# A vision tower on eight cores: expert 2's output kept, second norm and router work reordered in steps 1 to 4

**Profile.** How to read it: one execution, slowest core, us unless ns; L and a number is a source line. 1 busy time by engine, 2 the same in 40 slices (tenths; PEclk the granted TensorE clock), 3 DMA queues, 4 the chain that set the end, 5 groups by cost and what they waited for, 6 DMA issues and landing times.

```text
span 195.0 us, 8989 instructions; the slowest of 8 cores (190.1 to 195.0 us)
## 1 busy us (share of the span) xinstructions
PE 170.6 (87%) x3952; PEld 138.1 (71%) x3952; DVE 137.4 (70%) x306; ACT 114.5 (59%) x245; POOL 112.8 (58%) x137
## 2 busy tenths in 40 slices
PE   7879996888789788899898879989998999998980
PEld 6779874667668666678676658867877878885670
DVE  0003777558346679688999869996997896999782
ACT  3012754745596678896676466846956966662120
POOL 8200355730222127685585758999987985963921
PEclk9979999999999999999999999999999999999997
DMA  7859930000000160121200182314341003010002
GB/s 154 238 164 277 314 138 3 5 5 0 3 0 3 40 125 7 54 67 49 57 3 7 32 246 63 87 34 129 78 151 35 3 7 87 5 32 5 3 3 61
DMA packets 7061, 13.54 MB, mean 69 GB/s; under 512 B 1256, under 2 KB 2800, under 8 KB 7024
## 3 DMA queue, kind: packets, MB, share of 16 engines
q1 hardware_dynamic: 6592, 12.09, 22.1%
q10 hardware_dynamic: 432, 0.88, 1.8%
HBM read 12.67 MB, written 0.30 MB: 67 GB/s over the span
## 4 chain that ended last, share of the span: by engine, by line
PE 55%; DVE 13%; POOL 9%; DMA 8%; issue 7%; ACT 4%; ACTq 1%; DVEq 0%; POOLq 0%
PE proj L324 23%; PE scb L468 6%; POOL maxdiag L1256 5%; DMA xpix<-in_pixels 5%; PE valb L500 4%; PE scb L456 4%; PE mxb L445 3%; DVE rowmax L963 3%; PE valb L488 3%; PE proj L396 3%; DMA gate_all<-gate_dram 3%; DVE rsum L976 2%; PE valb L324 2%; POOL h L1233 2%; ACT VP L765 2%
## 5 line engine op out<-in xcount | busy, mean ns | idle before, releaser
L1256 POOL TENSOR_TENSOR maxdiag<-rowmax,ct 128x288 bf16<-128x288 f32 x72 | 47.7, 683 | 53.3 <-DVE rowmax L963 52.9
L963 DVE TENSOR_REDUCE rowmax<-mxb 128x8 f32<-128x288 f32 x72 | 29.5, 452 | 14.4 <-PE mxb L445 14.0
L976 DVE RECIPROCAL rsum<-valb 128x144 f32<-128x144 f32 x35 | 36.7, 1050 | 3.4 <-PE valb L488 3.1
L774 ACT ACTIVATE probs<-scb 128x576 f32<-128x576 f32 x36 | 23.5, 652 | 26.2 <-PE scb L468 26.1
L324 PE MATMUL proj<-x_hi,w_hi 128*128 128x288 f32 x84 | 27.5, 328 | 3.0 <-DVE gated L1012 0.9
L1247 POOL TENSOR_TENSOR w_lo<-wx,w_hi 128x512 fp32r<-128x512 f32 x21 | 26.5, 1278 | 0.0
L954 DVE TENSOR_SCALAR KM<-kf,ct 128x288 bf16<-128x288 f32 x36 | 23.6, 695 | 4.1 <-ACT kf L712 3.2
L324 PE MATMUL proj<-x_lo,w_hi 128*128 128x288 f32 x84 | 24.8, 295 | 0.0
L468 PE MATMUL scb<-QM,kf 32*36 32x72 f32 x1152 | 24.6, 222 | 0.1
L324 PE MATMUL proj<-x_hi,w_lo 128*128 128x288 f32 x84 | 24.6, 293 | 0.0
L324 PEld LDWEIGHTS proj<-x_hi,w_hi 128*128 128x128 f32 x84 | 15.7, 187 | 9.1 <-issue 4.0
(11 more groups left out here) (164 smaller groups left out, 315.1 us busy)
## 6 DMA issues: line engine op xcount, KB each, us to landing
wx<-in_wqkv SPq DMA_DIRECT2D x15, 256.0 KB, 3.1
wx<-in_wqkv SPq DMA_DIRECT2D x3, 768.0 KB, 10.7
wo<-in_wout SPq DMA_DIRECT2D x8, 256.0 KB, 4.3
gate_all<-gate_dram SPq DMA_DIRECT2D x8, 144.0 KB, 3.5
w<-in_w_attn SPq DMA_DIRECT2D x2, 512.0 KB, 5.5
xpix<-in_pixels ACTq DMA_DIRECT2D x1, 432.0 KB, 9.5
tokw<-in_tok_W SPq DMA_DIRECT2D x1, 384.0 KB, 7.5
ct<-in_table SPq DMA_DIRECT2D x1, 375.0 KB, 9.4
```

The costliest lines, as they stand in the source:

```text
L774: act_f(probs[:, k % 2].rearrange("p c h t -> p c (h t)"), scb[:, :, 0:NH * T], ACT.Exp, scale=HD ** -0.5)\
L963: v.tensor_reduce(rowmax[:, k % 2, c], mxb[:, c, 0:NH * T].rearrange("p (h t) -> p h t", t=T), AX, ALU.max)\
L976: v.reciprocal(rsum[:, k % 2], (bank[2] if at_end else valb[k % 2])[:, HT:2 * HT]).then_inc(S["rsum_ready"], 1)
L1256: g_.tensor_tensor(maxdiag[:, k % 2, c], rowmax[:, k % 2, c].unsqueeze(2).to_broadcast([P, NH, T]), const("negdiag").unsqueeze(1).to_broad ...
```

**Old kernel.**

- median of 3 runs: 197.05 us (194.44 to 197.35)
- profiled execution: 197.1 us
- its span, slowest core (all cores 190.1 to 195.0): 195.0 us
- TensorE matmul busy: 170.6 us, 87%
- VectorE busy: 137.4 us, 70%
- ScalarE busy: 114.5 us, 59%
- GpSimd busy: 112.8 us, 58%
- matmul busy, 50 to 60, 60 to 70, 70 to 80 us: 8.37, 8.85, 7.82 us
- matmul busy, 100 to 110, 110 to 120 us: 8.71, 8.69 us
- GpSimd busy, 120 to 130, 130 to 140 us: 10.00, 9.89 us

**Task.**

```python
h = patches(x) @ W.T + b                       # 64 images x 36 tokens x 256
h = h + attention(layernorm(h))                # 16 heads of 16, rotary, softmax
y = layernorm(h)
r = relu(layernorm(y @ rW1.T + rb1) * ln_g + ln_b)
probs = softmax(r @ rW2.T + rb2)               # 8 experts
gates = top 2 of probs, divided by their sum, 0 elsewhere
out = sum over experts e of gates[e] * (attention_e(y) @ oW[e].T + ob[e])
h = h + out                                    # every expert sees every token
```

**Patch.**

- Expert 2's output is read from PSUM by ScalarE in step 4 into an SBUF buffer of its own, and VectorE multiplies it by its gate two pairs later; before, VectorE gated it straight from PSUM.
- At the second norm, ScalarE squares before it copies V and takes the root before it copies the turned V; TensorE sums the variance before it transposes V, and replicates ahead of the scores.
- Expert 1's second value projection, its transposes and expert 2's second value projection move to other places in step 1.
- The router's replication goes to a values bank and comes after step 3's key projection.
- Step 3's masked keys for step 4 are made by GpSimd.

```diff
+        second_out = xpix[:, 0:KC]
...
@@ def values(s, p) (TensorE)
+                if (s, p) == (2, 0):
+                    wait(("r_normed", 1))
@@ def attend(s, early, late) (TensorE)
+                    if (s, p) == (1, 0):
+                        replicate(1, 1)
                     scores(s, p)
@@ def items(s) (TensorE)
-                        1: [router_mean, lambda: project_qk(2, 1, 0, ("q_prep", 5)), lambda: project_qk(2, 1, 1, ("k_kept", 3)),
-                            lambda: project_v(1, 1, ("k_kept", 4))],
-                        2: [lambda: project_v(2, 0, ("q_prep", 6))],
-                        3: [lambda: project_v(2, 1, v_free(1, 1)), lambda: turn_v(2, 0), lambda: turn_v(2, 1)],
+                        1: [router_mean, lambda: project_qk(2, 1, 0, ("q_prep", 5)), lambda: project_qk(2, 1, 1, ("k_kept", 3))],
+                        2: [lambda: turn_v(1, 1), lambda: project_v(2, 0, ("q_prep", 6))],
+                        3: [lambda: turn_v(2, 0), lambda: turn_v(2, 1)],
...
-                free_1 = ("out_read", (s - 3) * UNITS + 2) if s > 2 else ("r_normed", 1)
+                free_1 = ("out_read", (s - 3) * UNITS + 2) if s > 2 else v_free(s, 1)
@@ def router_replicate()
-                wait(("rdiag_ready", 1), v_free(2, 1))
-                mm(bank[1][:, 0:TOK], ones[:], rdiag[:].rearrange("k t n -> k (t n)"), start=True, stop=True).then_inc(S["rrep_done"], 1)
+                wait(("rdiag_ready", 1), ("o_ready", 2 * PAIRS - 1))
+                mm(valb[0][:, 0:TOK], ones[:], rdiag[:].rearrange("k t n -> k (t n)"), start=True, stop=True).then_inc(S["rrep_done"], 1)
@@ TensorE's main order
             project_v(1, 0, ("q_prep", UNITS + 1))
+            variance(1, 1)
             turn_v(1, 0, ("k_kept", 1))
-            variance(1, 1)
             for s in range(1, STEPS):
                 early, late = {}, items(s)
                 if s == 1:
-                    early[0] = [lambda: replicate(1, 1)]
-                    early[2] = [router_variance, lambda: turn_v(1, 1), lambda: wait(("rvar_kept", 1))]
+                    early[2] = [lambda: project_v(1, 1, ("k_kept", 4)), router_variance, lambda: wait(("rvar_kept", 1))]
+                    early[3] = [lambda: project_v(2, 1, v_free(1, 1))]
...
                 if s == 2:
-                    late[0].insert(1, router_replicate)
+                    late[0].append(router_replicate)
@@ ScalarE
+            def keep_second_out(g):
+
+                act.wait_ge(S["out_done"], 2 * UNITS + g + 1)
+                act_f(second_out[:, g], proj[g][:, 0:TOK], ACT.Identity, bias=obias[:, 1, g:g + 1], scale=1.0).then_inc(S["out_read"], 1)
...
+                if s == 4:
+                    work[0] += [lambda: keep_second_out(0), lambda: keep_second_out(1)]
...
+            square(1, 1)
             keep_vt(1, 0)
-            square(1, 1)
-            copy_v(1, 0, (0,))
             root(1, 1)
             load_table(ACT.Exp)
+            copy_v(1, 0, (0,))
...
-                3: [lambda: split_w(3, 1), lambda: keep_vt(2, 1), lambda: split_w(3, 2), lambda: copy_v(2, 0), lambda: copy_v(2, 1)],
+                3: [lambda: keep_vt(2, 1), lambda: split_w(3, 1), lambda: split_w(3, 2), lambda: copy_v(2, 0), lambda: copy_v(2, 1)],
@@ VectorE
+            def gate_second():
+
+                dve.wait_ge(gate_loaded[1], 16)
+                for g in range(KC):
+                    dve.wait_ge(S["out_read"], UNITS + g + 1)
+                    v.tensor_tensor(gated[:, g], second_out[:, g], gate_all[:, 1], ALU.mult).then_inc(S["second_gated"], 1)
...
-                    if p == 0 and 3 < s < LAST:
+                    if p == 0 and 4 < s < LAST:
                         gate_out(s - 2, 0)
...
-                    if p == 0 and 3 < s < LAST:
+                    if p == 0 and 4 < s < LAST:
                         gate_out(s - 2, 1)
+                    if (s, p) == (4, 2):
+                        gate_second()
...
-                    if s < LAST and p < 3:
+                    if s < LAST and p < 3 and s != 3:
                         work[p].append(lambda p=p: prepare_k(s + 1, p - 1))
...
-                v.tensor_tensor(r[:], r[:], bank[1][:, 0:TOK], ALU.mult).then_inc(S["r_normed"], 1)
+                v.tensor_tensor(r[:], r[:], bank[6][:, 0:TOK], ALU.mult).then_inc(S["r_normed"], 1)
@@ GpSimd
+            def mask_k(s, k):
+
+                pool.wait_ge(S["k_kept"], (s - 1) * UNITS + k + 1)
+                for x in range(2):
+                    last = g_.tensor_tensor(KM[:, s % 2, k, x], kf[:, s % 2, k], const("xmask")[:, x:x + 1].to_broadcast([P, TOK]), ALU.mult)
+                last.then_inc(S["k_prep"], 1)
...
+                    if s == 3 and p in (1, 2):
+                        mask_k(s + 1, p - 1)
```

More of the change, by code:

```diff
@@ L187, in build @@
             "r_done r_ready rmean_done rcentered rsquared rvar_done rvar_kept root_step rdiag_ready rrep_done r_normed r_relu "
-            "logit_done gstep gexp top_ready gates_step gates_ready gtr_copied gate_stored first_gated last_sums half_kept half_gated half_added out_stored").split()}
+            "logit_done gstep gexp top_ready gates_step gates_ready gtr_copied gate_stored first_gated second_gated last_sums half_kept half_gated half_added out_stored").split()}
         TOK_GROUPS = ((0, 1), (1, 3), (3, FC))
@@ L1229, in add_out @@
                 for g in range(KC):
-                    pool.wait_ge(*((S["first_gated"], g + 1) if s == 1 else (S["out_read"], (s - 1) * UNITS + g + 1)))
+                    pool.wait_ge(*((S[("first_gated", "second_gated")[s - 1]], g + 1) if s < 3 else (S["out_read"], (s - 1) * UNITS + g + 1)))
                     if s == 2:
```

**Forecast.** From the second norm to mid step 4 the kernel was taken to run at TensorE's pace with small stalls; removing 1.1 + 1.2 + 0.4 + 0.7 + 0.5 + 0.6 = 4.5 us gave 192.6 us, range 189.8 to 195.6 us.

**Effect.** The edit saved 1.4% of the run time.

| | before | after |
|---|---|---|
| median, 20 runs each | 196.69 us | 193.57 us |
| ratio, 95% interval | | 0.9855 (0.9826 to 0.9883) |
| profiled execution, slowest core | 195.0 us | 191.5 us |
| all cores | 190.1 to 195.0 us | 187.5 to 191.5 us |

The change makes the kernel 3.1 us faster, less than 2% and less than the 4.1 us that 192.6 us would have been. On some executions one or both halves of the chip ran at a lower clock, or the time stood over 1.5% above the kernel's fastest; these are left out of every ratio.

What follows compares the result with a forecast made beforehand.

Steps and rivals of the forecast that it cites:

- The norm: At the second norm, TensorE's idle 0.83 and 0.55 us would largely go, as the reordered norm runs under other work: 1.1 us.
- V's projections: Expert 1's second value projection, placed after the next scores, would no longer wait for the kept keys: 1.2 us.
- The router's bank: Step 3's key projection would lose its 0.5 us wait for r but still wait for ScalarE's V copies: 0.4 us.
- The masks on GpSimd: In step 3, moving key masks off late VectorE would remove TensorE's wait for maxima, 0.7 us, and bring gates earlier.
- Expert 2's kept output: In step 4, idle ScalarE empties the bank behind the gates, 0.5 us; maxima no longer queue behind VectorE's wait, 0.6 us.
- The 0.6 us for maxima: In step 4, gain claimed because maxima would no longer queue behind VectorE's wait for the gates: 0.6 us.
- strongest counter-case: GpSimd and ScalarE run late with moved work, delaying maxima and split weights in steps 3 to 5; time about 197 us.

**Why the forecast came out right in range and too large in gain.**

The forecast was 192.6 us, a gain of 4.5 us summed from stalls of TensorE, with a range of 189.8 to 195.6 us and 0.56 on faster by over 2%. Measured were 193.57 against 196.69 us, ratio 0.9855. That is inside the band within 2%, to which the forecast had given 0.40. The main cause of the gain is the second norm and the V projections in step 1, together with gates that come in time. With the norm and V alone TensorE stood 2.1 us ahead of the kernel before at the start of step 4, of 3.4 us with the whole change; but it then waited 0.9 us in the mean for a bank behind the gates, and 1.45 us of lead were left at step 5's second pair. The router's new place and the masks on GpSimd took that wait away and brought the lead to 3.56 us. The main cause of the shortfall is expert 2's kept output: with it alone put back, TensorE reached step 5's second pair 0.74 us sooner than in the changed kernel.

Term by term, as leads of TensorE averaged over eight cores, each part added to those above it. Waits that nothing in the profile ends leave each number open by some 0.3 us:

- **The norm, forecast 1.1 us, measured 0.7.** Alone it brought 0.75 us at step 1's second pair, 0.71 us at step 4 and 0.45 us at step 5's second pair. The mechanism was right. What was missed is that ScalarE's copy of V, moved behind the root, now ends last: the query projection after it waits 0.57 us for that copy.
- **V's projections, forecast 1.2 us, measured 1.4.** Added to the norm they brought 1.39 us more at step 4. At step 5's second pair 1.0 us of it was left, as TensorE, now earlier, waited for gates that were not.
- **The router's bank, forecast 0.4 us, measured 0.45 at step 4, and 1.1 behind the gates.** With norm and V step 4 began 71.56 us after step 0's last pair, with the router added 71.11 us. ScalarE's copies of V remain a wait of 0.45 us, as foreseen. Not foreseen is what followed: the wait for the gated bank fell from 0.9 us in the mean on six cores to 0.35 us on four, and at step 5's second pair the router's part is 92.60 - 91.49 = 1.11 us.
- **The masks on GpSimd, forecast 0.7 us, measured 0.65 at step 4.** Putting them back alone set TensorE back by 0.65 us at step 4. With the output put back, so that the gates matter, the masks bring 91.49 - 90.49 = 1.0 us at step 5's second pair. The net hid two larger sides. VectorE's two masks had taken 3.2 us on all eight cores of the kernel before, because the second stood for 2.6 us while GpSimd worked. The view of the chain of the kernel before, 99 to 103 us, shows it, and GpSimd's timeline below shows its instructions:

```profile
99.20 0.16 DVE KM L954
99.36 2.63 issue
102.00 0.36 DVE KM L954
```

```profile
98.14 1.28 POOL L1247 TENSOR_TENSOR w_lo<-wx,w_hi 128x512 fp32r<-128x512 f32 x1
99.37 1.30 POOL L1256 TENSOR_TENSOR maxdiag<-rowmax,ct 128x288 bf16<-128x288 f32 x2
100.63 1.28 POOL L1237 TENSOR_TENSOR wo_lo<-wo,wo_hi 128x512 fp32r<-128x512 f32 x1
```

  The mask goes on 0.1 us after GpSimd's last instruction ends at 101.91. The same two masks take 0.65 us where GpSimd has nothing to do, and 1.39 us beside two spread maxima. VectorE, same core:

```profile
58.47 0.65 DVE L954 TENSOR_SCALAR KM<-kf,ct 128x288 bf16<-128x288 f32 x2 [2.44 <-ACT kf L712]
61.74 1.39 DVE L954 TENSOR_SCALAR KM<-kf,ct 128x288 bf16<-128x288 f32 x2
```

  The Trainium skill says in "SBUF — State Buffer", section "SBUF: two separate sides", that VectorE and GpSimd share a pair of ports as an exclusive lock, taken by GpSimd's instructions and by VectorE's in a mode that uses two ports or with two SBUF inputs, and that the loser blocks fully. The rows fit this, though none shows the mode that the masks ran in; and here the mask did not get its turn at the end of one instruction, but was passed over by three more, the two spread maxima and `wo_lo`. Against the 3.2 us stands a new wait: GpSimd's masks come behind its spread maxima, end at 103.48 us, and hold the maxima of step 4 for 0.71 us on every core.
- **Expert 2's kept output, forecast 0.5 + 0.6 us, measured -0.7.** This is the step that failed. It said that TensorE loses 0.9 us at the bank behind the gates, that ScalarE, idle, gives the bank sooner, and that maxima come 0.6 us sooner too. Four things were wrong with it. First, the 0.9 us was the slowest core's; in the kernel before the wait stood on three of eight cores (1.33, 0.94 and 0.21 us), 0.3 us in the mean. Second, the rest of the change takes that wait away: without the kept output, and with router and masks moved, no core waited for the bank in step 4, as the gates came early enough by then. Third, ScalarE's copy starts only after its exponentials and costs a wait of 0.49 us on all eight. Fourth, gating from PSUM is one instruction of 0.52 us per chunk, gating from the kept copy is another of about 0.9 us per chunk, in pair 3, where VectorE has no room: TensorE then waits 0.73 us for the next maxima and 0.37 us for V. With the multiplies behind the masks the first of these went and the second grew to between 0.89 and 1.42 us on the eight cores. The 0.6 us for maxima had no wait behind it: TensorE does not wait for spread maxima in step 4 of the kernel before.

At step 5's second pair the parts are 0.45 + 1.00 + 1.11 + 1.00 - 0.74 = 2.82 us, the lead of the whole change there. From there to the last pair the kernels before and after take 51.64 and 51.86 us, so the lead is carried to the end, apart from 0.2 us. The first four parts come to 3.56 us, where the forecast had 3.4; that is in part luck, as norm and V brought less than forecast (1.45 for 2.3 us) and router and masks more (2.11 for 1.1 us). The forecast's strongest counter-case, GpSimd and ScalarE late with the work moved to them, happened in small: 0.71 us for GpSimd's masks and 0.49 us for ScalarE's copy.

**What to carry to other kernels.**

A wait read on the slowest core is that core's; before it enters a sum, look at whether all cores show it, and whether another part of the same change moves it: the wait for the gated bank was 0.3 us in the mean before, 0.9 us with the work ahead of it made faster, and nothing with the gates earlier. Moving a read out of PSUM to a second buffer frees the bank, but it adds a copy and turns one fused instruction into two: price the second one in the stage where it will stand; if its engine has no gap there, its order in the list may only choose who waits, as it did here. And when one part of a change speeds up what another part hides, measure them apart; here the kept output was worth leaving out.

**What the runs showed of the hardware.**

TensorE's waits without a releaser in the profile come at the same few instructions on whichever cores show them, but not on every core and not with the same length. In the changed kernel the group of key products in step 6 breaks after its eighth of 32 matmuls; the wait there was 1.17, 0.90, 0.35, 0.59 and 0.67 us on cores 0, 1, 3, 4 and 5, and none over 0.15 us on the other three. One row of the kernel after, core 5:

```profile
141.54 0.58 PE L469 MATMUL scb<-QM,kf 32*36 32x72 f32 x24 [0.67 <-issue]
```

Summed over a core (from 50 us on, without the waits for masks) such waits came to 0 to 2.1 us in the kernel before and 0 to 2.5 us in the kernel after. This is as much as the parts of this change are worth, and it falls on the time through the slowest core; it is why the parts were measured by averages over eight cores at fixed points of the program, and not by times. Waits at fixed instructions could be waits for the instructions themselves; no run here shows it. The Trainium skill, "Runtime: NRT & Kernel Launch", section "Instruction fetch mechanics", says that an engine's instructions stream in blocks by a DMA queue of their own and that crossing a block is mostly hidden. The profile does list such a queue (31 instruction packets, 0.51 MB, before and after), but whether its transfers end these waits, and whether the transfers of weights lengthen them, was not tried.
